# A layernorm, attention and expert-FFN kernel: another order of transfers and small operations around clusters of three passes

**Trace summary.** The page is one execution under the profiler, slowest core; times in us unless marked ns, Lnnn a source line. Parts: engine busy times, 40 slices in busy tenths (PEclk is TensorE's granted clock), DMA queues, the critical chain, the costliest instruction groups (busy, mean ns, idle before and its releaser), DMA issues. The chain is left out here.

```text
span 733.3 us, 23369 instructions
## 1 busy us (share of the span) xinstructions
PE 602.3 (82%) x9068; PEld 338.1 (46%) x9068; DVE 536.7 (73%) x1077; ACT 421.2 (57%) x546; POOL 416.2 (57%) x697
## 2 busy tenths in 40 slices
PE   2377797969799797979889797979979797969875
PEld 1235353535446363635545363644636363634523
DVE  4369796959778696968878696978878696767701
ACT  1212574747567474756657474756657574746671
POOL 4414374747647374756748374765747474753453
PEclk9658799999989999999999899999999999997997
DMA  2333334253444425343444425244443525343120
GB/s 84 99 110 90 90 83 131 79 144 95 132 124 120 128 78 153 94 136 111 145 123 110 140 72 151 91 144 114 138 126 98 144 83 137 92 128 97 46 64 29
DMA packets 90022, 79.83 MB, mean 109 GB/s; under 512 B 26158, under 2 KB 73774, under 8 KB 89902
## 3 DMA queue, kind: packets, MB, share of 16 engines
q1 hardware_dynamic: 81274, 66.06, 33.2%
q10 hardware_dynamic: 8640, 12.29, 4.8%
HBM read 52.40 MB, written 25.13 MB: 106 GB/s over the span
## 5 line engine op out<-in xcount | busy, mean ns | idle before, releaser
L963 DVE TENSOR_REDUCE block_max<-ring_ps 128x16 f32<-128x1024 f32 x288 | 341.1, 1214 | 69.6 <-PE ring_ps L726 68.6
L552 ACT ACTIVATE probs<-ring_ps 128x1024 f32<-128x1024 f32 x288 | 284.0, 1023 | 186.0 <-PE ring_ps L689 184.8
L462 POOL TENSOR_SCALAR_AFFINE_SELECT probs<-probs 64x256 f32<-64x256 f32 x512 | 203.7, 414 | 135.0 <-ACT probs L552 112.6
L689 PE MATMUL ring_ps<-q_stack,k_stack 51*64 51x512 bf16 (+7 forms) x2048 | 123.5, 305 | 73.4 <-DMA q_stack<-m_parts 51.1
L751 PE MATMUL pv_ps<-probs,v_pad 128*32 128x512 f32 (+7 forms) x2048 | 170.9, 444 | 1.4 <-POOL probs L462 0.8
L726 PE MATMUL ring_ps<-k_stack,q_stack 48*64 48x512 bf16 (+7 forms) x2048 | 119.8, 297 | 0.0
L495 POOL TENSOR_TENSOR rope_a<-rope_a,rope_b 128x512 f32<-128x512 f32 x31 | 39.7, 1279 | 135.3 <-DVE rope_b L1002 133.4
L689 PEld LDWEIGHTS ring_ps<-q_stack,k_stack 51*64 51x64 bf16 x2048 | 50.8, 109 | 122.2 <-issue 114.0
L751 PEld LDWEIGHTS pv_ps<-probs,v_pad 128*32 128x32 f32 x2048 | 53.1, 114 | 85.5 <-issue 75.6
L585 ACT ACTIVATE hT<-misc_ps,b_sb 128x512 f32<-128x512 f32 x64 | 44.0, 687 | 62.4 <-PE misc_ps L789 61.1
L717 PE MATMUL ring_ps<-mask 64*64 64x128 bf16 (+1 forms) x1152 | 69.5, 228 | 4.0 <-issue 3.2
(11 more groups left out here) (79 smaller groups left out, 645.2 us busy)
## 6 DMA issues: line engine op xcount, KB each, us to landing
w_sb<-in_L_ffn_W_dram SPq DMA_DIRECT2D x32, 256.0 KB, 2.8
pv_dram<-pv_sb ACTq DMA_DIRECT2D x30, 256.0 KB, 2.7
q_parts_dram<-parts SPq DMA_DIRECT2D x32, 192.0 KB, 2.8
q_stack<-q_parts_dram SPq DMA_DIRECT2D x64, 96.0 KB
k_parts_dram<-parts SPq DMA_DIRECT2D x32, 192.0 KB, 3.5
k_stack<-k_parts_dram SPq DMA_DIRECT2D x64, 96.0 KB
x_in<-in_L_attn_x_dram SPq DMA_DIRECT2D x16, 256.0 KB, 4.2
q_stack<-q_parts_dram SPq DMA_DIRECT2D x64, 64.0 KB
```

What stands on the lines that cost most here:

```text
L462: pool.affine_select(out=view, in_=view, compare_op=ALU.is_ge, fill=0.0, base=0, pattern=[[0, view.shape[1]], [1, KB]], channel_multiplier ...
L552: nc.scalar.activation(probs[:, k % 9, :], scores_buf(k)[:, :], ACT.Exp, scale=SCALE)\
L689: last = nc.tensor.matmul(scores_buf(k)[64 * r:64 * r + 64, BANK * g + col:BANK * g + col + S - KB * j], k_stack[par][heads, c + KB * j:c ...
L963: nc.vector.tensor_reduce(block_max[:, k // 9, k % 9, :], max_buf(k)[:, :].rearrange("q (a c) -> q a c", c=KB), AX.X, ALU.max).then_inc(bl ...
```

**Timings so far.**

| | before |
|---|---|
| median of 3 runs | 734.0 us (732.59 to 736.41) |
| the profiled execution | 735.49 us, span 733.3 us |
| TensorE matmul busy | 602.3 us (82%) |
| VectorE busy | 536.7 us (73%) |
| ScalarE busy | 421.2 us (57%) |
| GpSimd busy | 416.2 us (57%) |
| mean granted TensorE clock | 0.921 of full |
| DMA | 79.83 MB, 90022 packets |

**Reference program.**

```python
xn = layernorm(x)
q, k, v = split(xn @ w_qkv)                  # 16 heads of 8
q, k = rope(q), rope(k)
p = softmax(causal(q @ k.T * 8 ** -0.5))
attn = (p @ v) @ w_out
e = argmax(xn.mean(tokens) @ Wr + br)        # one of 8 experts for the row
ffn = relu(xn @ W1[e] + b1[e]) @ W2[e] + b2[e]
out = x + attn + ffn
```

**Change tried.** The maxima rows of half 0 are issued by ScalarE (gaps 9 and 10) and no longer by SyncE; GpSimd makes the last of the three parts of the negated maxima. SyncE's order is another, and it takes over the two transfers of the reciprocals from ScalarE. The q_stack transfers of half 0 are split around the write of k's parts. The x transposes stand in gap 6, ahead of FFN2 in gap 7; the layernorm statistics and variances are made one row ahead; several small operations stand in other gaps.

```diff
-    GROUP_GAP = {..., 5: (0, 4), 6: (1, 0), 8: (1, 1), 9: (1, 2), 10: (1, 3), 11: (1, 4)}
+    GROUP_GAP = {...,            6: (1, 0), 8: (1, 1), 9: (1, 2), 10: (1, 3), 11: (1, 4)}
@@ SyncE @@
-            def load_m_rows(b, off, half, par):
-                sp.wait_ge(m_split, at(8, b, off, 4 * half + 3))
+            def load_m_rows(b, half, par):
+                sp.wait_ge(m_last, at(2, b, 0, half))
...
+                if has(0):
+                    load_m_rows(b, 1, par)
                 if has(-1) and b != B:
                     gather(b, -1)
-                if has(0):
-                    load_m_rows(b, 0, 1, par)
-                if has(2):
-                    write_parts(b, 0)
-                    load_stack(b, 2, 0, par, at(SLOTS, b, 0, 8), 0)
-                    write_parts(b, 1)
                 if has(0):
                     ... x_res
+                if has(2):
+                    write_parts(b, 0)
+                if has(-1) and b != B:
+                    write_recips(b)
                 if has(4):
                     ... x_in
+                if has(-1) and b != B:
+                    spread_recips(b)
                 if has(2):
+                    load_stack(b, 2, 0, par, at(SLOTS, b, 0, 8), 0, (0,))
+                    write_parts(b, 1)
+                    load_stack(b, 2, 0, par, at(SLOTS, b, 0, 8), 0, (1,))
                     load_stack(b, 2, 0, par, at(SLOTS, b, 0, 8), 1)
-                if has(1):
-                    load_m_rows(b, 1, 0, 1 - par)
@@ GpSimd @@
+            def last_of_max(b, off, half):
+                pool.wait_ge(m_split, at(6, b, off, 3 * half + 2))
+                pool.tensor_tensor(m_parts[:, half, 2, :], m_rest[:, half, :], m_parts[:, half, 1, :], ALU.subtract)\
+                    .then_inc(m_last, 1)
...
+                    if c == 0 and has(3):
+                        deviations(b)
                     if c == 0 and has(-1):
                         residual(b, par)
+                    if c == 2 and has(0):
+                        last_of_max(b, 0, 1)
+                    if c == 5 and has(2):
+                        if b != -2:
+                            rotate(b, 1)
+                        last_part(b, 0)
+                    if c == 6 and has(2) and b != -2:
+                        rest(b, 1)
+                    if c == 6 and has(0):
+                        mask_group(b, 0, 4)
+                    if c == 7 and has(2) and b != -2:
+                        last_part(b, 1)
...
+                    if c == 7 and has(3):
+                        rest_of_xnT(b, par)
+                    if c == 7 and has(2):
                         rest_of_w1(b)
-                    if c == 8 and has(-1) and b != B:
+                    if c == 8 and has(1):
+                        last_of_max(b, 1, 0)
+                    if c == 9 and has(-1) and b != B:
                         normalise(b)
-                    if c == 9 and has(3):
-                        rest_of_xnT(b, par)
@@ ScalarE @@
+            def load_m_rows(b, par, parts_of):
+                act.wait_ge(m_last, at(2, b, 1, 0))
+                for part in parts_of:
+                    for r in range(2):
+                        nc.scalar.dma_start(*m_rows(0, 1 - par, part, r)).then_inc(m_rows_loaded[0], 16)
...
+                    if c == 9:
+                        if has(0) and b != B - 1:
+                            write_pv(b, 0, 0)
+                        if has(1):
+                            load_m_rows(b, par, (0,))
+                    if c == 10 and has(1):
+                        load_m_rows(b, par, (1, 2))
@@ TensorE @@
-                if c == 6 and has(1):
-                    ffn2(b, par)
-                if c == 7 and has(3):
+                if c == 6 and has(3):
                     transpose_x(b)
+                if c == 7 and has(1):
+                    ffn2(b, par)
...             # project_out: gap 9 -> 10; project(b, 3, ..): gap 10 -> 9
@@ VectorE @@
-                nc.vector.tensor_tensor(m_parts[:, half, 2, :], m_rest[:, :], m_parts[:, half, 1, :],
-                                        ALU.subtract).then_inc(m_split, 1)
...             # reciprocals: gap 5 -> 6; ln_apply: 6 -> 4; row_maxima and add_bias: 6 -> 7;
...             # rope(b, 3, 0): 10 -> 9; add_residual: 9 -> 10; ln_variances: row b+4 in gap 10
```

More of the change, by code:

```diff
@@ L101, in chunks @@
         return [k for what, k in cluster(c) if what == kind]
-    GROUP_GAP = {1: (0, 0), 2: (0, 1), 3: (0, 2), 4: (0, 3), 5: (0, 4),
+    GROUP_GAP = {1: (0, 0), 2: (0, 1), 3: (0, 2), 4: (0, 3),
                  6: (1, 0), 8: (1, 1), 9: (1, 2), 10: (1, 3), 11: (1, 4)}
@@ L178, in layernorm_attention_moe_kernel @@
         row_max = sb("row_max", [128, 2, PH, NBLK], fp32)
-        m_rest = sb("m_rest", [64, KB], fp32)
+        m_rest = sb("m_rest", [64, 2, KB], fp32)
         m_parts = sb("m_parts", [64, 2, 3, KB], bf16)
@@ L253, in layernorm_attention_moe_kernel @@
         m_split = sem("m_split")
+        m_last = sem("m_last")
         m_rows_loaded = [sem(f"m_rows_loaded{h}") for h in range(2)]
@@ L289, in max_buf, with m_rows @@
             return ring_ps[(2 * k + 1) % 3]
+        def m_rows(half, par, part, r):
+            col = half * HALF_COLS + 2 * S * r
+            return (q_stack[par][M_ROW + part:128:ROW_GROUP, col:col + 2 * S].rearrange("g (a q) -> g a q", q=KB),
+                    m_parts[32 * r:32 * r + 32, half, part, :])
         tokens_ps = [ring_ps[0][:, BANK * half:BANK * half + BANK] for half in range(2)]
@@ L333, in write_parts, with load_stack @@
                                  parts[64 * half:64 * half + 64, qk, :, :]).then_inc(parts_written[qk][half], 16)
-            def load_stack(b, off, half, par, last_use, qk):
+            def load_stack(b, off, half, par, last_use, qk, groups=(0, 1)):
                 if later(last_use):
@@ L340, in load_stack @@
                 cols = slice(half * HALF_COLS, (half + 1) * HALF_COLS)
-                for g in range(2):
+                for g in groups:
                     src = (q_parts_dram, k_parts_dram)[qk][half, 0:3 * DH, g * HALF_COLS:(g + 1) * HALF_COLS]\
@@ L351, in load_stack @@
                             sp.dma_start(k_stack[par][to, cols], src[:, 0:n, :]).then_inc(stack_loaded[half], 16)
-            def load_m_rows(b, off, half, par):
-                sp.wait_ge(m_split, at(8, b, off, 4 * half + 3))
+            def load_m_rows(b, half, par):
+                sp.wait_ge(m_last, at(2, b, 0, half))
                 for part in range(3):
                     for r in range(2):
[L357 to L360, removed]
+                        sp.dma_start(*m_rows(half, par, part, r)).then_inc(m_rows_loaded[half], 16)
             def gather(b, off):
@@ L368, in gather, with write_recips, spread_recips @@
                 sp.dma_start(numer[:, :], heads[:, 0, :, :]).then_inc(gathered, 16)
+            def write_recips(b):
+                heads = pv_dram.rearrange("(h e d) n -> h e d n", e=2, d=DH)
+                sp.wait_ge(recip_done, at(1, b, -1, 0))
+                sp.dma_start(heads[:, 1, 0, :], recip[:, :]).then_inc(recip_written, 16)
+            def spread_recips(b):
+                heads = pv_dram.rearrange("(h e d) n -> h e d n", e=2, d=DH)
+                sp.wait_ge(recip_written, at(16, b, -1, 15))
+                if later(v := at(1, b, -2, 0)):
+                    sp.wait_ge(attn_done, v)
+                sp.dma_start(denom[:, :], heads[:, 1, 0:1, :].to_broadcast([16, DH, S])).then_inc(recip_spread, 16)
             def load_experts(b, par):
@@ L509, in step @@
                 for c in range(GAPS):
+                    if c == 0 and has(3):
+                        deviations(b)
                     if c == 0 and has(-1):
                         residual(b, par)
+                    if c == 2 and has(0):
[10 more added lines that the diff above has]
+                        last_part(b, 1)
+                    if c in GROUP_GAP and has(0):
+                        mask_group(b, *GROUP_GAP[c])
                     if c == 1 and has(2):
                         rotate(b, 0)
[L514 to L525, removed]
                     if c == 3 and has(2):
                         rest(b, 0)
-                    if c == 6 and has(2):
+                    if c == 7 and has(3):
+                        rest_of_xnT(b, par)
+                    if c == 7 and has(2):
                         rest_of_w1(b)
-                    if c == 8 and has(-1) and b != B:
+                    if c == 8 and has(1):
+                        last_of_max(b, 1, 0)
+                    if c == 9 and has(-1) and b != B:
                         normalise(b)
-                    if c == 9 and has(3):
-                        rest_of_xnT(b, par)
                     if c == 7 and b == -3:
@@ L568, in write_pv @@
                 nc.scalar.dma_start(pv_dram[128 * half:128 * half + 128, :], pv_sb[:, half, :]).then_inc(pv_written, 16)
```

(113 more changed lines are left out.)

**Effect.** Run time went down by 10.8%.

The kernel after takes 655.1 us (median of 4 runs, 653.29 to 657.39) where the kernel before takes 734.2 us: a ratio of 0.892 (95% interval 0.889 to 0.896), 79 us less. That is under the low end of the range, 662 us.

What follows compares the result with a forecast made beforehand. TensorE was taken to bound the steady state, with one stop per row boundary. From 734 us, 51.1 for stops and 21 for the clock, less 13 of new waits, gave 675, discounted to 680 us, range 662 to 710.

Steps and rivals of the forecast that it cites:

- What bounds the kernel, and where it stops: Steady state: TensorE bounds it, busy 36.3 of 41 us a row; almost all the rest is one stop at the row boundary.
- The maxima rows come late since SyncE is busy; ScalarE's issuing cures it.: Row boundary: with ScalarE issuing the six transfers, rows are there by 365.5 us and the stops, 51.1 us, go.
- the moves of x transposes, FFN2, projections and conversions shift work between gaps and should not shorten it: Within a row: these moves were expected to bring no gain, with 1 us a row charged for new short waits.
- The new waits: In each row: new short waits of 1 us, 13 us in all, since VectorE comes close to its bound.
- The clock: Behind each boundary stop: TensorE's slow stretch at 0.52 of its clock goes, saving 13 times 1.6 = 21 us.
- The discount: On the total: forecast raised from 675 to 680 us because some clock dips may stay.
- The sum: Whole run: 51.1 us for stops plus 21 for the clock, less 13 of new waits: 59 us off 734.
- The way to the other side: Exponentials and FFN1 in gap 8 delayed, each row loses more than it gained: about 745 us; slower by over 0.5%: 0.07.

**Why the prediction came out too high.**

The main cause of the 79 us is this: at every row boundary TensorE stopped for 3 to 5 us (13 waits with 51.1 us, and two of 3.25 and 4.95 us that the profile put down to issue, 59.3 us in all) because SyncE's serial chain of transfers ended too late. The chain writes q's three bf16 parts to DRAM, loads q_stack, writes k's parts, brings in x, loads k_stack and at last the maxima rows of half 0, which the first scores of a row need: 18.7 us from its start to those scores. It began late because GpSimd made q's third part behind other work in gap 6. With that single operation moved to gap 5, and every transfer where it was, the kernel took 668.7 us against 732.8.

- **What bounds the kernel, and where it stops.** I said that TensorE bounds it and that the one stop that matters is at the row boundary. That was right: in the kernel after, one stop of 2.96 us ahead of the very first scores is left of the fifteen, and a row takes 36.05 us with TensorE busy for 34.73.
- **The maxima rows come late since SyncE is busy; ScalarE's issuing cures it.** Right as far as it went, but not the whole lever. ScalarE's issuing alone, put into the kernel before, gave 685.0 us, 50 of the 79 us. With the six transfers given back to SyncE in the kernel after, it took 659.6 us against 655.1, a difference within the noise. SyncE issuing the maxima rows ahead of k_stack in the kernel before gave nothing (738.4 against 734.9), since the stop then stood on k_stack.
- **The step that failed: "the moves of x transposes, FFN2, projections and conversions shift work between gaps and should not shorten it", with 1 us a row charged for new waits.** With the moves of computation alone and the transfers as before, the kernel took 663.5 us against 732.8. They make q's third part earlier, so that the chain of 18.7 us ends in time. I had read this chain only from its middle on, and not followed it back to what starts it. My 680 us was near what the kernel does without the moves: with ScalarE's issuing alone it took 685.0 us, and fourteen rows held 42.7 us without matmuls. With the whole change they held 20.6 us.
- **The new waits.** Before, the fourteen rows held 75.8 us without matmuls, of which 54.7 were the stops at their ends, so 21.1 us were other time; after, they held 20.6 us in all. The 13 us that I charged for new waits did not come. Over the whole run, fill and drain included, the idle time other than the stops grew by 2.7 us.
- **The clock.** I took 13 times 1.6 us, 21 us. In the fourteen rows TensorE's busy time fell by 20.2 us for the same matmuls, so the term was about right in size there; another 6.0 us came outside these rows, in the fill and the drain, which my sum did not cover. Behind a stop the scores with 512 columns take 0.64 us and not 0.41, at a granted clock of 0.52 of full, near the lower of the two levels, 1.2 GHz. The discount of 5 us for dips that might stay was not due: the granted clock of a row after is 1.00. The Trainium skill (TensorE: Matmul & The Clock Gate, § Part 1: The HAM clock gate) says that the throttled level is the default and that activity releases it. The trace of the kernel before agrees: in the 3.5 us behind one stop the granted clock is 0.52 with TensorE busy for 3.40 us, in the next 3.5 us it is 1.00. Behind twelve of the fifteen stops the first scores already took 0.47 us or more. Behind the other three they took 0.41 us and the clock fell a little later, to a mean of 0.66 to 0.69 over the first 3.5 to 4 us.
- **The sum.** The forecast fall was 54 us, the spans differ by 79.8 us. The stops gave 56.3 us (59.3 less the 2.96 that are left) where I had 51.1, since two of them stand under issue in the view of waits and I had not counted them: 5.2 us. The new waits were 2.7 us and not 13: 10.3 us. The clock gave 26.2 us and not 21: 5.2 us. The discount was 5 us. Together these are 25.7 us.
- **The way to the other side** (ScalarE's issues delay the exponentials, GpSimd's subtractions hold up FFN1) did not come as I had it. TensorE does wait more for exponentials, 10.8 us in 35 times against 0.7 us in three, but not because of ScalarE's issues: with these six transfers on SyncE it still waits 10.1 us in 33 times. For the remainder of a weight, GpSimd's subtraction, it waits 4.2 us once.

The parts of the change do not add up, since they cure the same stop: 50 us for ScalarE's issue, 64 us for q's part, 69 us for all moves of computation, and SyncE's new order alone costs 29 us. Of the last 8 to 10 us, between the moves of computation and the whole change, 8.8 us stand in the trace as short waits ahead of the scores of half 1, whose maxima rows the new order issues earlier; how much of them is SyncE's order and how much ScalarE's issue was not run. What the other moves of computation add to the move of q's part (663.5 against 668.7 us) was not taken apart, and the side effect on VectorE was not tried apart from the chain.

**What to carry to other kernels.**

When an engine waits for a transfer that was issued late, follow the issuing queue back to the instruction that released its first link: a serial queue hands a delay at its start to everything behind it, and exchanging two of its links can leave the wait as long as it was, under another name. Price each move of a producer that feeds such a queue, even of one small operation on an engine that is half idle. A reordered queue can also stall in the middle on a wait that was harmless at its old place, so look at what each moved transfer waits for.

**What the runs showed of the hardware.**

- An issue is dear beside its payload: each of the six maxima transfers moves 4 KB and holds SyncE for 0.50 us at the median, ScalarE for 0.52 us; of SyncE's chain of 18.7 us in the kernel before 15.0 us are issuing (1.32 + 3.90 + 1.30 + 0.80 + 0.54 + 3.86 + 3.31). The Trainium skill (DMA: Bandwidth & Descriptors, § Issuing engines are not separate DMA queues) says that issuing from several engines saves only the sequencer's time to initiate, and that this is usually small relative to the DMA. Here it was not small: six issues given to ScalarE, 3.31 us of SyncE's time in a row, were worth 50 us over the run where the queue was late, and at most some 4 us, within the noise, where it was not.
- The same VectorE operation on 128x128 values takes from 334 to 1328 ns in the kernel before. Four of them took 3.39 us while GpSimd ran three operations with two SBUF operands, and 1.73 us in the kernel after, beside part of one such operation and masks. The Trainium skill (SBUF — State Buffer, § SBUF: two separate sides) tells of a pair of ports that VectorE and GpSimd take from one another for whole instructions, where VectorE's operation is in a 2-port mode or has two SBUF inputs. The rows fit such a lock, and with one GpSimd operation moved from gap 6 to gap 5 the mean of this operation fell from 865 to 550 ns; but which mode it runs in no row shows, and no run took GpSimd's work away.
